# Reciprocals three tiles ahead of their additions, and GpSimd's offsets one tile ahead, in the memory turns of a small language model

## The chip, the cores and the metric

The kernel runs on the eight cores of one Trainium2 chip. Each core takes two of the sixteen sequences and runs the same program. The time is the device time of the slowest core in microseconds (us). The program is written with one instruction stream for each engine: TensorE (PE in the rows, its weight loads PEld), VectorE (DVE), ScalarE (ACT), GpSimd (POOL) and SyncE (SP). The streams meet only in semaphores.

## The reference, cut to what matters

A token embedding is followed by a state space layer, a product-key memory layer, a window attention and a mixture of eight experts. The change lies in the memory layer, which for each of 8 heads computes:

```
q = (x @ Wq).reshape(b, n, HEADS, DIM) * DIM ** (-0.5)
kv_scores, indices = _pk(x, Wq_pk, pk_keys)      # the 16 best of 64 x 64 key pairs, softmaxed
k = jnp.einsum('bnhk,bnhkd->bnhd', kv_scores, keys_table[ind])
v = jnp.einsum('bnhk,bnhkd->bnhd', kv_scores, values_table[ind])
sim = jnp.where(causal, jnp.einsum('bihd,bjhd->bhij', q, k), neg)
attn = jax.nn.softmax(sim, axis=-1)
out = jnp.einsum('bhij,bjhd->bhid', attn, v)
```

Nothing is gathered in the kernel. The 16 weights of a token are spread over all 4096 table rows (a weight of zero for a row that is not among the best), and the table of the head is multiplied by these weights on TensorE.

## The kernel before

**Turns and tiles.** The memory layer is 16 turns (N = 16, a head and a sequence each). A turn n is 32 tiles (JT = 32), one for each 128 rows of the head's table; g = 32 n + jp counts all tiles. Every engine's loop goes over n and jp and puts side jobs between the tiles by the number jp; what stands first in the loop is first in that engine's queue, and no engine leaves its order.

**One tile.** TensorE makes the pair scores of a tile (`pair_scores`, line 1037, three tiles ahead). ScalarE takes their exponent (`exps`, L1255). VectorE keeps it where the score is high enough (`weights`, L1448, one tile ahead). In three tiles of four ("split" tiles) ScalarE rounds the weights (`high_weights`, L1259) and GpSimd computes what the rounding left (`low_weights`, L982); four tiles later TensorE multiplies the table by them in three products (L1060, L1065, L1068). The fourth tile has one plain product in two passes (L1063). `pair_scores(g + 3)` waits for `weights(g - 1)`, because four banks of PSUM go round; `weights(g)` waits for the product of tile g - 6, because six buffers go round.

**Table work on VectorE.** In the turns 0 to 13 VectorE also rounds a part of the next head's table (`table_high`, the cast of L1361, in tiles 11, 19, 26 and 29) and takes the difference (`table_low`, L1367, in tiles 13, 25, 27 and 30). Both read and write SBUF only.

**The attention of the turn before** (m = n - 1) is spread over the tiles of turn n, four row blocks `it` with these places: `sim=9 + 4 * it, peak=10 + 4 * it, exp=12 + 4 * it, turn=13 + 4 * it, copy=14 + 4 * it, out=15 + 4 * it, add=16 + 4 * it`. TensorE makes the scores (`sim`), VectorE their maximum (`att_peak`, L1473), ScalarE the exponents and their row sums `rsum` (`att_exp`, L1286), TensorE transposes them (`prob_turn`, L1136), ScalarE copies them out of PSUM, TensorE multiplies by the values (`att_out`, L1149), and VectorE adds the result, scaled by the reciprocal of the row sum, to `h` (`att_add`: the reciprocal is L1479, the addition L1483). `prob_turn` of block it waits for the addition of block it - 1, whose bank it reuses.

**The next turn's ranking** lies in the same tiles: VectorE selects the best scores, GpSimd forms the candidates (`combine`, before tile 9) and the offsets (`offsets`: L958, L962, L964), VectorE adds the offsets in tile 21 (`bounded`, L1427, waits for L962), ScalarE halves the result in tile 23, VectorE takes the remainder there (`low`, L1435), and so on to the score pieces of the next turn.

Of the kernel before, what the change touches and what calls it, by code (L numbers as in the profile page):

```python
# [20 lines left out]
TT = S // P  # L21
# [69 lines left out]
def measure(nc, k, ch, g, to):  # L91

    norm, V = k["norm"], nc.vector
    rows = range(g * TT, (g + 1) * TT)
    for t in rows:
        ch.add(V.bn_stats(norm["six"][:, t, :], k["h"][:, t, :]))
    ch.wait()
    for t in rows:
        ch.add(V.bn_aggr(norm["mean_var"][:, t, :], norm["six"][:, t, :]))
    ch.wait()  # L100
    at = slice(g * TT, (g + 1) * TT)
    V.tensor_scalar(norm["var"][:, at], norm["mean_var"][:, at, 1], EPS, None, ALU.add).then_inc(norm["measured"], 1)
    ch.link(V.tensor_tensor(to[:, at, :], k["h"][:, at, :], bcast(norm["mean_var"][:, at, 0:1], [P, TT, D]), ALU.subtract))
# [17 lines left out]
def bcast(ap, shape):  # L121

    return ap.broadcast_to(shape)
# [681 lines left out]
def split(jp):  # L805

    return jp % GROUP < SPLIT
# [7 lines left out]
def memory_turns(nc, io, k, t):  # L815
# [14 lines left out]
    N = H * B  # L830
# [10 lines left out]
    with ExitStack() as c:  # L841
        def sb(name, shape, dt=F32):
            return c.enter_context(nc.sbuf_tensor(f"k_{name}", shape, dt))

        def sem(name):
            return c.enter_context(nc.semaphore(f"k_{name}"))
# [31 lines left out]
        rsum = sb("rsum", [P, TT])  # L878
        rinv = sb("rinv", [P, TT])
        s = {x: sem(x) for x in (  # L880
            "xturned", "xhigh", "xlow", "zpieces", "zinv", "finals", "pool", "scores", "sscopy", "ranked", "cands", "offsets",
            "tops", "zexp", "abready", "abturned", "hi", "lo", "pieces", "zready", "exp", "weight", "whigh", "vhigh", "wlow", "thigh",
            "tlow", "product", "kvcopy", "qready", "qcopy", "zrow", "zrcopy", "zbcast", "kready", "vproj", "vready",
            "sim", "peaked", "prob", "probt", "ptcopy", "attout", "added", "firstlow", "dve")}
# [6 lines left out]
        def order(m, it):  # L891

            return it if m < N - 1 else TT - 1 - it
# [38 lines left out]
        @block.sync  # L932
        def _(sp):
            for hd in range(2, H):
                sp.wait_ge(s["product"], (hd - 1) * B * JT)
                sp.dma_start(table[:, hd % 2].rearrange("p t d -> p (t d)"),
                             io["table"][:, hd * JT * P:(hd + 1) * JT * P]).then_inc(t["loaded"][hd % 2], 16)

        @block.gpsimd
        def _(pool):  # L940
            G = nc.gpsimd

            def combine(n):

                pool.wait_ge(s["ranked"], 2 * TT * (n + 1))
                G.tensor_tensor(under[:], best[:], bcast(best[:, :, :, 0:1], [P, 2, TT, TOPK]), ALU.subtract).then_inc(s["cands"], 1)
                pool.wait_ge(s["cands"], CANDS * n + 1)
                for a, m, cnt, at in RUNS:
                    o = cand[:, :, at:at + m * cnt].rearrange("p t (m c) -> p t m c", m=m)
                    G.tensor_tensor(o, bcast(under[:, 0, :, a:a + m].unsqueeze(3), [P, TT, m, cnt]),  # L950
                                    bcast(under[:, 1, :, 0:cnt].unsqueeze(2), [P, TT, m, cnt]), ALU.add).then_inc(s["cands"], 1)

            pch = Chain(pool, s["pool"])

            def offsets(n):

                pool.wait_ge(s["finals"], TT * (n + 1))
                pch.link(G.tensor_scalar(sm[:], final[:, :, TOPK - 1], -(1.0 + 2.0 ** -20), 2.0 ** -16, ALU.mult, ALU.add))  # L958
                if n:
                    pool.wait_ge(s["abready"], n)  # L960
                    pool.wait_ge(s["zexp"], n)
                G.tensor_scalar(shift[:, :, :, 1], bcast(sm[:].unsqueeze(2), [P, TT, 2]), CAP, -SHIFT, ALU.min, ALU.add).then_inc(s["offsets"], 1)  # L962
                pool.wait_ge(s["offsets"], n + 1)
                G.tensor_tensor(junk[:, 0], final[:], bcast(shift[:, :, 0, 1:2], [P, TT, TOPK]), ALU.add).then_inc(s["tops"], 1)  # L964

            def inverse_pieces(n):

                j = n % 2
                pool.wait_ge(s["zinv"], n + 1)
                if n >= 2:  # L970
                    pool.wait_ge(s["zrow"], n - 1)
                pch.link(G.tensor_copy(zp[:, j, 0], zi[:, j, :]))
                pch.link(G.tensor_tensor(zleft[:, 0], zi[:, j, :], zp[:, j, 0], ALU.subtract))
                pch.link(G.tensor_copy(zp[:, j, 1], zleft[:, 0]))
                pch.link(G.tensor_tensor(zleft[:, 1], zleft[:, 0], zp[:, j, 1], ALU.subtract))
                G.tensor_copy(zp[:, j, 2], zleft[:, 1]).then_inc(s["zpieces"], 1)

            def low_weights(g):

                high_ready(pool, g)  # L980
                r = g % RING
                G.tensor_tensor(wlow[:, r, :], wt[:, r, :], whigh[:, r, :].bitcast(F32), ALU.subtract).then_inc(s["wlow"], 1)  # L982

            combine(0)
            offsets(0)
            inverse_pieces(0)
            raw, high, low = half_table(t, 1)
            G.tensor_tensor(low, raw, high.bitcast(F32), ALU.subtract).then_inc(s["firstlow"], 1)
            for n in range(N):
                for jp in range(JT):  # L990
                    if n + 1 < N:
                        if jp == 9:
                            combine(n + 1)
                        if jp == 19:
                            offsets(n + 1)
                        if jp == 27:
                            inverse_pieces(n + 1)
                    if split(jp):
                        low_weights(n * JT + jp)
# [350 lines left out]
        def _(e):  # L1350
            V = nc.vector
            ch = Chain(e, s["dve"])
# [16 lines left out]
            done = {}  # L1369
# [98 lines left out]
            def att_peak(m, it):  # L1468
# [3 lines left out]
                e.wait_ge(s["sim"], 4 * m + i + 1)  # L1472
                V.tensor_reduce(peak[:, it:it + 1], places(m, it)[0][:, 0:w], AX.X, ALU.max, negate=True).then_inc(s["peaked"], 1)  # L1473

            def att_add(m, it):

                i = order(m, it)
                e.wait_ge(s["prob"], 4 * m + i + 1)
                ch.add(V.reciprocal(rinv[:, it:it + 1], rsum[:, it:it + 1]))  # L1479
                e.wait_ge(s["attout"], 4 * m + i + 1)  # L1480
                ch.wait()
                at = h[:, m % B * TT + it, :]
                V.scalar_tensor_tensor(at, places(m, it)[2][:, 0:D], rinv[:, it:it + 1], at, ALU.mult, ALU.add).then_inc(s["added"], 1)  # L1483

# [12 lines left out]
            for b in range(B):  # L1497
                at = slice(b * S, (b + 1) * S)
# [6 lines left out]
            for n in range(N):  # L1505
                m, ahead = n - 1, n + 1 < N
                for jp in range(JT):
                    if m >= 0:
                        if jp == 7:
                            scale_keys(m)  # L1510
                        if jp == 9:
                            scale_values(m)
                        for it, at in enumerate(ATT):
                            if jp == at["peak"]:
                                att_peak(m, it)
                            if jp == at["add"]:
                                att_add(m, it)
                    if ahead:
                        for step, i in STEPS.get(jp, ()):
                            step(n + 1, i)  # L1520
                    if n // B + 1 < H:
                        for i, (high_at, low_at) in enumerate(PART_AT):
                            if jp == high_at:
                                table_high(n // B + 1, n % B * PARTS + i)
                            if jp == low_at:
                                table_low(n // B + 1, n % B * PARTS + i)
                    if n * JT + jp + 1 < N * JT:
                        weights(n * JT + jp + 1)
                    if jp in VECTOR_HIGH:
                        high_weights(n * JT + jp)  # L1530
            scale_keys(N - 1)
            scale_values(N - 1)
            for it in reversed(range(TT)):
                att_peak(N - 1, it)
            measure(nc, k, ch, 0, k["normal"])
            for it in reversed(range(TT)):
                att_add(N - 1, it)
            e.wait_ge(s["added"], 4 * N)
            measure(nc, k, ch, 1, k["normal"])
# [584 lines left out]
```

## Time and profile before

| | us |
|---|---|
| median of 3 runs | 819.2 (817.64 to 829.43) |
| the profiled execution | 815.91 |
| its span on the slowest core | 814.1 (all cores 810.3 to 814.1) |

The span is counted from the first to the last instruction of a core, so that 1.8 us of the profiled execution lie around it. The median of the runs is 3.3 us above the profiled execution. A profile row gives the start in us from the span's start, the duration, the engine and the line, what is written and read, and in brackets the idle time of the engine before it with what ended it. Successive rows of one engine overlap a little, since an instruction begins while the one before drains.

### The profile page before, as it was taken

The numbers are of one execution on the slowest core, as the hardware profiler recorded it, in microseconds if no ns is written. First come the engines' busy times: TensorE is split into PE (matmuls) and PEld (weight loads), VectorE is DVE, ScalarE is ACT, GpSimd is POOL, SyncE is SP. The second block draws the span as 40 slices with busy tenths as digits, with TensorE's granted clock in tenths as the row PEclk, the third lists the DMA queues.
The fourth block names the chain that finished last, engine by engine and source line by source line (L and its number), as shares of the span: only waits on it lengthen the run. The fifth ranks groups of instructions, "written<-read, shape, count | busy, mean of one in ns | idle before, by whom it ended". The sixth has DMA issues, their size and how long they took to land. (4 is left out here: it accounts for less than half of the span.)

```text
span 814.1 us, 14488 instructions; the slowest of 8 cores (810.3 to 814.1 us)
## 1 busy us (share of the span) xinstructions
PE 768.9 (94%) x4200; PEld 537.7 (66%) x4200; DVE 704.5 (87%) x2018; ACT 663.0 (81%) x1348; POOL 600.1 (74%) x697
## 2 busy tenths in 40 slices
PE   7977789999999999999999999999999999998886
PEld 6937456767676767676767676767676767676565
DVE  7796679999999999999999999999999997756546
ACT  7623789999898999998989999989899999975541
POOL 1631698888888888888888888888888888863410
PEclk7799699999999999999999999999999999999989
DMA  9200000020002000200020002000200000000000
GB/s 231 89 1 1 1 1 0 1 105 1 2 1 104 2 1 2 104 2 1 2 104 1 1 1 104 1 1 2 104 1 1 1 1 2 1 0 2 1 1 14
DMA packets 4520, 20.23 MB, mean 25 GB/s; under 512 B 2207, under 2 KB 2790, under 8 KB 3386
## 3 DMA queue, kind: packets, MB, share of 16 engines
q1 hardware_dynamic: 4442, 19.30, 6.9%
q8 instruction: 35, 0.57, 0.3%
q14 instruction: 43, 0.35, 0.1%
HBM read 19.04 MB, written 0.26 MB: 24 GB/s over the span
## 5 line engine op out<-in xcount | busy, mean ns | idle before, releaser
L982 POOL TENSOR_TENSOR k_wlow<-k_w,k_whigh 128x512 fp32r<-128x512 f32 x384 | 493.9, 1309 | 83.5 <-ACT k_whigh L1259 83.4
L1448 DVE SCALAR_TENSOR_TENSOR k_w<-bank,k_ew 128x512 f32<-128x512 f32 x512 | 345.1, 679 | 23.5 <-PE bank L1068 14.0
L1255 ACT ACTIVATE k_ew<-bank 128x512 f32<-128x512 f32 x512 | 298.4, 596 | 9.9 <-PE bank L1037 7.4
L1259 ACT ACTIVATE k_whigh<-k_w 128x512 fp32r<-128x512 f32 x384 | 242.3, 631 | 41.2 <-DVE k_w L1448 38.5
L1060 PE MATMUL bank<-k_whigh,k_thigh 128*128 128x512 f32 x384 | 216.2, 563 | 4.0 <-ACT k_kvs L1271 3.6
L1037 PE MATMUL bank<-k_pieces,k_sel 128*128 128x512 f16 x512 | 198.8, 390 | 8.5 <-DVE k_w L1448 7.4
L1068 PE MATMUL bank<-k_wlow,k_thigh 128*128 128x512 f32 x384 | 154.9, 403 | 0.3 <-POOL k_wlow L982 0.3
L1065 PE MATMUL bank<-k_whigh,k_tlow 128*128 128x512 f32 x384 | 154.1, 401 | 0.0
L1063 PE MATMUL bank<-k_w,k_table 128*128 128x512 f32 x256 | 133.3, 602 | 0.0
L1037 PEld LDWEIGHTS bank<-k_pieces,k_sel 128*128 128x128 f16 x512 | 54.1, 106 | 92.6 <-issue 46.6
L1060 PEld LDWEIGHTS bank<-k_whigh,k_thigh 128*128 128x128 f32 x384 | 74.9, 195 | 26.9 <-issue 16.9
L1068 PEld LDWEIGHTS bank<-k_wlow,k_thigh 128*128 128x128 f32 x384 | 72.5, 189 | 16.5 <-POOL k_wlow L982 0.7
L1065 PEld LDWEIGHTS bank<-k_whigh,k_tlow 128*128 128x128 f32 x384 | 73.5, 191 | 9.6
L1149 PEld LDWEIGHTS bank<-k_vp,k_pt 128*128 128x128 f32 x300 | 53.4, 189 | 20.4 <-issue 14.3
L1367 DVE TENSOR_TENSOR k_tlow<-k_table,k_thigh 128x384 fp32r<-128x384 f32 x56 | 55.3, 987 | 0.0
L1361 DVE CAST k_thigh<-k_table 128x384 fp32r<-128x384 f32 x56 | 52.9, 944 | 0.0
L1149 PE MATMUL bank<-k_vp,k_pt 128*128 128x64 f32 x300 | 47.9, 249 | 0.0
L1063 PEld LDWEIGHTS bank<-k_w,k_table 128*128 128x128 f32 x256 | 45.8, 193 | 2.2
L1248 ACT ACTIVATE k_pieces<-bank 128x1024 f16<-128x1024 f16 x32 | 32.7, 1023 | 2.5 <-PE bank L1027 2.3
L1473 DVE TENSOR_REDUCE k_peak<-bank 128x1 f32<-128x128 f32 (+3 forms) x64 | 30.8, 483 | 2.0 <-PE bank L1121 1.8
L1286 ACT ACTIVATE k_pr<-bank,k_peak 128x128 f32<-128x128 f32 (+3 forms) x60 | 31.9, 532 | 0.0
L1102 PEld LDWEIGHTS bank<-k_wo,k_kvs 128*128 128x128 f32 x128 | 22.4, 190 | 13.1 <-DVE k_ks L1460 9.5
(303 smaller groups left out, 1127.1 us busy)
## 6 DMA issues: line engine op xcount, KB each, us to landing
k_table<-in_table SPq DMA_DIRECT2D x8, 2048.0 KB, 8.6
k_sel<-in_pair_sel SPq DMA_DIRECT2D x1, 512.0 KB
wtab<-in_w_tables SPq DMA_DIRECT2D x1, 288.0 KB, 3.1
bxcx<-in_ssm_bc SPq DMA_DIRECT2D x1, 256.0 KB, 3.0
wk<-in_wq_pk_keys SPq DMA_DIRECT2D x1, 256.0 KB, 5.0
out<-h SPq DMA_DIRECT2D x2, 128.0 KB, 2.0
e_w<-in_w SPq DMA_DIRECT2D x1, 130.0 KB
wq<-in_wq SPq DMA_DIRECT2D x1, 128.0 KB
```

Source lines behind the costliest of these rows:

```text
L982: G.tensor_tensor(wlow[:, r, :], wt[:, r, :], whigh[:, r, :].bitcast(F32), ALU.subtract).then_inc(s["wlow"], 1)
L1037: T.matmul(Z[jp % 4][:], sel[:, jp // (JT // 4) % 2, jp % (JT // 4), :], pieces[:, n % 2, jp // (JT // 4), :], start=True, stop=True).then ...
L1060: T.matmul(KV[:], thigh[:, hd % 2, at, :], whigh[:, r, :], start=first, stop=False)
L1063: T.matmul(KV[:], table[:, hd % 2, jp, :], wt[:, r, :], start=first, stop=end).then_inc(s["product"], 1)
L1065: T.matmul(KV[:], tlow[:, hd % 2, at, :], whigh[:, r, :], start=False, stop=False)
L1068: T.matmul(KV[:], thigh[:, hd % 2, at, :], wlow[:, r, :], start=False, stop=end).then_inc(s["product"], 1)
L1149: last = T.matmul(to[:, 0:D], turned[:, x * P:(x + 1) * P], vp[:, x, :], start=(x == 0), stop=(x == it))
L1255: A.activation(ew[:, g % 4, :], Z[g % 4][:], ACT.Exp).then_inc(s["exp"], 1)
L1259: A.activation(whigh[:, g % RING, :], wt[:, g % RING, :], ACT.Copy).then_inc(s["whigh"], 1)
L1361: V.tensor_copy(high, raw).then_inc(s["thigh"], 1)
L1367: V.tensor_tensor(low, raw, high.bitcast(F32), ALU.subtract).then_inc(s["tlow"], 1)
L1448: V.scalar_tensor_tensor(wt[:, g % RING, :], Z[g % 4][:], -SHIFT, ew[:, g % 4, :], ALU.is_ge, ALU.mult).then_inc(s["weight"], 1)
```

## The change

Three things change, all in the memory layer.

- The reciprocal leaves `att_add` and becomes `att_inverse`, called in the tile 13 + 4 it (the place `turn`), that is in the tiles 13, 17, 21 and 25; the addition stays in tile 16 + 4 it, and waits for its reciprocal by that instruction's own count instead of for everything that VectorE has counted so far.
- In the last turn's attention, after the loop, each reciprocal is issued ahead of the addition of the block before.
- GpSimd's `offsets(n + 1)` are issued at tile 18 instead of 19, ahead of `low_weights` of tile 18.

```
-                        if jp == 19:
+                        if jp == 18:
                             offsets(n + 1)
...
+            def att_inverse(m, it):
+
+                e.wait_ge(s["prob"], 4 * m + order(m, it) + 1)
+                done["rinv", it] = ch.add(V.reciprocal(rinv[:, it:it + 1], rsum[:, it:it + 1]))
+
             def att_add(m, it):
 
-                i = order(m, it)
-                e.wait_ge(s["prob"], 4 * m + i + 1)
-                ch.add(V.reciprocal(rinv[:, it:it + 1], rsum[:, it:it + 1]))
-                e.wait_ge(s["attout"], 4 * m + i + 1)
-                ch.wait()
+                e.wait_ge(s["attout"], 4 * m + order(m, it) + 1)
+                ch.after(done["rinv", it])
                 at = h[:, m % B * TT + it, :]
...
+                            if jp == at["turn"]:
+                                att_inverse(m, it)
...
+            att_inverse(N - 1, TT - 1)
             for it in reversed(range(TT)):
+                if it:
+                    att_inverse(N - 1, it - 1)
                 att_add(N - 1, it)
```

## Rows read from the trace of the kernel before

**Rows 1.** The page's first part: busy time and share of each engine.

```profile
PE 768.9 (94%) x4200; PEld 537.7 (66%) x4200; DVE 704.5 (87%) x2018; ACT 663.0 (81%) x1348; POOL 600.1 (74%) x697
```

**Rows 2.** Windows: turns 1, 7, 14; stretch, length, busy, clock, DMA.

```profile
125.39:165.49 40.10, 39.83 (x210) 27.75 (x208) 37.45 (x109) 37.02 (x78) 34.91 (x40) 1.00 0.00 1
...
367.28:407.65 40.37, 39.53 (x207) 27.38 (x205) 38.65 (x110) 36.95 (x77) 34.60 (x40) 1.00 0.00 1
649.80:689.62 39.82, 39.46 (x204) 27.03 (x203) 34.46 (x104) 37.32 (x78) 33.88 (x41) 1.00 0.00 1
```

**Rows 3.** Timeline of TensorE, pair scores of tile 3, turn 7, then turn 1.

```profile
369.72 1.02 PE L1063 MATMUL bank<-k_w,k_table 128*128 128x512 f32 x2
371.05 0.39 PE L1037 MATMUL bank<-k_pieces,k_sel 128*128 128x512 f16 x1 [0.31 <-DVE k_w L1448]
...
127.81 1.02 PE L1063 MATMUL bank<-k_w,k_table 128*128 128x512 f32 x2
128.67 0.38 PE L1037 MATMUL bank<-k_pieces,k_sel 128*128 128x512 f16 x1
```

**Rows 4.** Timeline of VectorE, tiles 25 to 30 of turn 7.

```profile
401.71 1.25 DVE L1367 TENSOR_TENSOR k_tlow<-k_table,k_thigh 128x384 fp32r<-128x384 f32 x1
...
406.88 0.15 DVE L1479 RECIPROCAL k_rinv<-k_rsum 128x1 f32<-128x1 f32 x1
407.14 0.28 DVE L1483 SCALAR_TENSOR_TENSOR h<-bank,k_rinv,h 128x64 f32<-128x64 f32 x1
...
407.94 1.27 DVE L1361 CAST k_thigh<-k_table 128x384 fp32r<-128x384 f32 x1
409.13 0.68 DVE L1448 SCALAR_TENSOR_TENSOR k_w<-bank,k_ew 128x512 f32<-128x512 f32 x1
409.73 1.04 DVE L1367 TENSOR_TENSOR k_tlow<-k_table,k_thigh 128x384 fp32r<-128x384 f32 x1
```

**Rows 5.** Timeline of GpSimd, tiles 24 and 28 of turn 7.

```profile
401.26 1.28 POOL L982 TENSOR_TENSOR k_wlow<-k_w,k_whigh 128x512 fp32r<-128x512 f32 x1 [1.25 <-ACT k_whigh L1259]
...
407.70 1.29 POOL L982 TENSOR_TENSOR k_wlow<-k_w,k_whigh 128x512 fp32r<-128x512 f32 x1 [0.24 <-ACT k_whigh L1259]
```

**Rows 6.** Timeline of core 7, turn 0, tiles 25 and 26, VectorE and GpSimd.

```profile
119.59 0.53 DVE L1367 TENSOR_TENSOR k_tlow<-k_table,k_thigh 128x384 fp32r<-128x384 f32 x1
...
119.61 1.65 POOL L982 TENSOR_TENSOR k_wlow<-k_w,k_whigh 128x512 fp32r<-128x512 f32 x1 [0.91 <-ACT k_whigh L1259]
...
121.56 1.46 DVE L1361 CAST k_thigh<-k_table 128x384 fp32r<-128x384 f32 x1
...
121.52 1.28 POOL L982 TENSOR_TENSOR k_wlow<-k_w,k_whigh 128x512 fp32r<-128x512 f32 x1 [0.27 <-ACT k_whigh L1259]
```

**Rows 7.** Timeline of VectorE, tile 29 of turn 0.

```profile
125.11 0.34 DVE L1361 CAST k_thigh<-k_table 128x384 fp32r<-128x384 f32 x1
```

**Rows 8.** Timeline of turn 1, tiles 13 to 19: VectorE, GpSimd, TensorE.

```profile
143.39 1.44 DVE L1367 TENSOR_TENSOR k_tlow<-k_table,k_thigh 128x384 fp32r<-128x384 f32 x1
...
143.13 1.28 POOL L982 TENSOR_TENSOR k_wlow<-k_w,k_whigh 128x512 fp32r<-128x512 f32 x1
...
147.60 0.15 DVE L1479 RECIPROCAL k_rinv<-k_rsum 128x1 f32<-128x1 f32 x1
147.86 0.28 DVE L1483 SCALAR_TENSOR_TENSOR h<-bank,k_rinv,h 128x64 f32<-128x64 f32 x1
...
148.20 0.44 PE L1136 MATMUL bank<-ident,k_pr 128*128 128x128 f32 x2 [0.27 <-DVE h L1483]
```

**Rows 9.** Timeline of turn 9, tile 13: VectorE, then GpSimd.

```profile
466.76 0.54 DVE L1367 TENSOR_TENSOR k_tlow<-k_table,k_thigh 128x384 fp32r<-128x384 f32 x1
...
466.78 1.67 POOL L982 TENSOR_TENSOR k_wlow<-k_w,k_whigh 128x512 fp32r<-128x512 f32 x1
```

**Rows 10.** Timeline of VectorE, tiles 21 and 23 of turn 7.

```profile
396.02 0.70 DVE L1427 SCALAR_TENSOR_TENSOR bank<-bank,k_shift 128x512 f32<-128x512 f32 x1 [0.19 <-POOL k_shift L962]
...
399.03 0.89 DVE L1435 TENSOR_TENSOR k_halves<-bank,k_halves 128x512 f16<-128x512 f32 x2 [0.35 <-ACT k_halves L1243]
```

## The prediction

> **What bounds the kernel now.** I read the page's busy shares first: TensorE 94%, VectorE 87% [rows 1]. That says TensorE, but not where it still waits, so I cut the memory turns into windows of one turn each, from the pair scores of tile 0 to those of the next turn. Turn 7 takes 40.37 us at a granted clock of 1.00 (the 2.4 GHz level) and stands for the turns 2 to 13, which differ from it by at most 0.02; turn 1 takes 40.10 and turn 14 39.82 [rows 2]. The two differences are the size of what can be won in a turn.
>
> Then I walked TensorE's timeline through turn 7. From tile 12 to tile 31 its matmuls follow one another at their usual spacing; what VectorE does late there costs nothing by itself. The wait lies at the turn's start: the pair scores of tile 3 stand 1.33 us behind the plain product in turn 7, but 0.86 us in turn 1, and the row names VectorE's weights as what ended it [rows 3]. So 0.47 us of each of the turns 2 to 14 are lost because VectorE comes late out of the turn before. Why it is late is seen in its own timeline: in the tiles 25 to 30 its table work takes 1.04 to 1.27 us an instruction [rows 4], while the same cast takes 0.34 us in turn 0 [rows 7]. Laid beside GpSimd's rows, the long ones all end a fixed time after the GpSimd instruction that was running: the difference of tile 25 ends at 402.96, 0.42 after the low weights' 402.54, the cast of tile 29 at 409.21, 0.22 after 408.99 [rows 4, 5]. VectorE's table work and GpSimd's work on SBUF exclude one another, and who comes second waits for the whole of the first.
>
> **Part by part.** *Reciprocal, tile 28 to 25.* Before, the reciprocal starts at 406.88 and the addition, which waits for it, at 407.14 [rows 4]. Without it the addition starts at 406.88: 0.26 us won in VectorE's queue. The cast of tile 29 then starts at 407.94 - 0.26 = 407.68. GpSimd's low weights of tile 28 start at 407.70 [rows 5], and that doesn't move: they follow ScalarE's rounding, which follows the weights of tile 28, ahead of the addition. So VectorE comes 0.02 us first where it came 0.24 us second. This is the step on which all hangs. In turn 0 of core 7 both orders are seen with GpSimd idle before: VectorE first by 0.02 took 0.53 us undisturbed, and GpSimd's instruction grew from 1.28 to 1.65; VectorE second by 0.04 took 1.46 [rows 6]. I take it that it wins: the cast takes 0.34 instead of 1.27 [rows 7], and the weights of tile 30 start at 407.68 + 0.34 - 0.08 = 407.94 (0.08 is the usual overlap, as 409.21 to 409.13 in [rows 4]) instead of 409.13. The difference of tile 30 then waits for GpSimd's lengthened instruction, at the latest 407.70 + 1.65 = 409.35, and ends by 409.77 instead of 410.77: the weights of tile 31 come at least 1.0 us earlier, and 0.47 are needed. The wait of [rows 3] goes.
>
> The Trainium skill, page "Perfetto Trace Analysis", section "GPSIMD Engine Instruction", warns to "treat a GPSIMD instruction's span in a hardware profile as unreliable", since eight processors start on their own and the row's start is that of one read. By it a lead of 0.02 us could not be read from the rows at all and the sum would be the 819 us of the first rival; against it, both contests of core 7 went as the starts say, 0.02 and 0.04 us apart [rows 6].
>
> *What is late next.* Turn 1 shows a turn whose predecessor did not come late: turn 0 has no attention, its cast of tile 29 took 0.34 [rows 7], and turn 1 has no wait at tile 3 [rows 3]. It wins more than that 0.47 at its start (the copy of the products comes earlier too), yet it is only 0.27 shorter than turn 7 [rows 2], because it loses in tile 19: VectorE, being early, issues the difference of tile 13 after GpSimd has begun (143.39 against 143.13), takes 1.44 instead of 0.54 [rows 8, 9], does its addition of block 0 late, and the transposes of block 1, which wait for that addition, idle 0.27 us by the row [rows 8]. Every turn from 2 on will be such a turn. But there the change helps again: the addition now starts at 147.60 instead of 147.86 [rows 8], and TensorE with it, 0.26 us. So a turn takes 40.10 - 0.26 = 39.84.
>
> *Reciprocal, tile 24 to 21.* 0.26 won, 0.07 paid for the reciprocal now in tile 25 (0.15 less the overlap of 0.08): the difference of tile 25 starts at 401.52 instead of 401.71, still behind GpSimd's 401.26, and ends with it as before [rows 4, 5]. Worth nothing. *Reciprocals now in 13 and 17:* 0.07 each; tile 13's is hidden behind GpSimd's instruction in a turn like turn 1, tile 17's by the addition that got shorter. All four read sums that ScalarE makes one tile earlier in its loop; VectorE is behind it there, so they put no wait ahead of the weights that queue behind them. *Offsets:* `bounded` stops waiting 0.19 us for GpSimd [rows 10]. What comes next on VectorE, `low` in tile 23, waits for ScalarE's halves, which stand in ScalarE's queue behind an exponent that waits for TensorE; so nothing, from 0 to -0.19 x 14 = -2.7 us if that queue moved. The low weights of tile 18 come later by the offsets' three short instructions, but are read four tiles on, when TensorE is at that product; with that cover gone the three, under 1 us together, would stand in each turn. *The last attention:* its reciprocals already lie in the wait for TensorE; 0 to -0.3.
>
> *Sum.* Turn 1: 0.26. Turns 2 to 13: 40.37 - 39.84 = 0.53 each, 6.4. Turn 14 has no table work, so nothing to lose in tile 13: the 0.27 by which turn 1 is shorter and what turn 1 loses in tile 19 (0.27 by the row, about 0.45 with the shorter spacing of matmuls), 0.7 in all. Turn 15 follows a turn without table work and is as before. Together 7.3 us, bounds 3.5 (turns like turn 1 as it stands, without the earlier addition) and 9.4 (0.7 in every turn). The profiled execution goes from 815.9 to 808.6, its span from 814.1 to 806.8; the median of the runs, 3.3 above it, from 819.2 to 812.
>
> **The rivals.** *GpSimd keeps the lock in tile 29.* Then the cast ends when it did, the 0.26 us are absorbed as in tile 25, and nothing moves: 819. For it speaks that 0.02 us is all there is; against it [rows 6]. *Slower, by tile 13:* if tile 29 is lost, the turns stay as they are, and the reciprocal of block 0 comes ahead of the difference of tile 13. In turn 9 VectorE is first there by 0.02 us (466.76 to 466.78 [rows 9]); with 0.07 more in front it comes second, ends at 466.78 + 1.28 + 0.42 = 468.48 instead of 467.30, and the addition of block 0, 1.18 - 0.26 later, holds up TensorE as in turn 1, some 0.45 us. By the same two rows of each turn, six of the turns 2 to 13 stand like turn 9, and the others have more room than the reciprocal takes. 6 x 0.45 = 2.7: 822. It decides as soon as the reciprocal takes longer than the room. *More than forecast:* GpSimd, whose low weights also come earlier in a turn that starts on time, gets out of the way in tile 13; 0.7 x 13 = 9.4: 810.
>
> **How the numbers follow.** Forecast 0.64 (809 to 816); no gain 0.13; slower by tile 13 0.11; more 0.12. The range 808 to 821 leaves out most of the slower case. Two per cent, about what a measurement of this kernel tells from no change, is 16 us, and no case reaches it: faster 0.03, same 0.95, slower 0.02.
>
> **What would show it.** Right: the cast of tile 29 at 0.34 to 0.4 us in the turns 1 to 13, no wait at the pair scores of tile 3, turns of 39.8 us, the difference of tile 13 at 1.4. `bounded` without its wait is certain and worth nothing. Wrong at the first step: the cast still at 1.27 and turns of 40.36. Wrong at the second: the cast short, but turns above 40.1 because a later wait in the tiles 13 to 23 eats it. The prediction fails upwards only if VectorE's delays in tile 13 reach TensorE in more than one place.

## The result and the profile after

The kernel after takes 810.65 us in the median of 22 runs, the kernel before 818.08 in as many on the same chips: a ratio of 0.9914, with a 95% interval of 0.9893 to 0.9936. That is 7 us or 0.9%, inside the range, 1.35 below the predicted 812, and under the 2% bound. A few runs of either kernel, two of the 22 after, found one half of the chip at a lower clock; the ratio leaves them out. The span of the profiled execution falls from 814.1 to 808.3 us. In the rows of the kernel after the reciprocal is L1478 and the addition L1485; the other lines are those of before.

The page's busy shares answer to [rows 1]: TensorE does the same work in a shorter span, and VectorE's busy time falls by 5.7 us although it has the same 2018 instructions. Only a part of that is blocked time that went: by the pages' lines the casts of L1361 take 35.6 us instead of 52.9, but the differences of L1367 take 70.0 instead of 55.3. Most of the blocked time has moved from the one to the other.

```profile
PE 768.1 (95%) x4200; PEld 537.6 (67%) x4200; DVE 698.8 (86%) x2018; ACT 657.8 (81%) x1348; POOL 601.5 (74%) x697
```

The windows of turns of the kernel after, answering to [rows 2] (stretch, length, busy time of each engine, granted clock, DMA): turns 0, 1, 2, 6, 7 and 14 of its slowest core.

```profile
85.85:124.65 38.80, 34.31 (x139) 19.65 (x140) 30.78 (x92) 32.62 (x61) 33.60 (x35) 0.84 0.00 1
124.65:164.82 40.17, 40.08 (x210) 27.59 (x208) 38.31 (x108) 37.03 (x78) 35.27 (x43) 1.00 0.00 1
164.82:206.11 41.29, 40.35 (x210) 27.63 (x209) 38.52 (x110) 36.92 (x78) 34.95 (x40) 1.00 0.16 52
325.83:365.63 39.80, 39.80 (x209) 27.74 (x208) 37.88 (x110) 36.98 (x78) 34.86 (x40) 1.00 0.14 54
365.63:405.58 39.95, 39.47 (x207) 27.38 (x205) 38.13 (x110) 36.63 (x77) 34.81 (x40) 1.00 0.01 1
646.37:685.43 39.06, 39.06 (x204) 27.17 (x203) 33.23 (x104) 37.10 (x78) 34.09 (x41) 1.00 0.00 1
```

The turns 2 to 13 now come in two lengths, 39.80 and 39.95 (39.84 was forecast), turn 14 at 39.06. Two things are unlike the forecast: turn 1 didn't become shorter (40.17, before 40.10), and a few turns, like turn 2 here, take 41.3. What the forecast didn't touch at all is turn 0: 38.80 here, and 41.16 on the profiled core of before.

```profile
84.23:125.39 41.16, 35.47 (x138) 20.80 (x139) 30.87 (x92) 33.12 (x61) 34.33 (x39) 0.80 0.00 1
```

The start of a turn, TensorE at the pair scores of tile 3 in turn 7 (start, duration, engine, line): they stand 0.86 us behind the plain product, no wait is named, and it is the distance that only turn 1 had in [rows 3], where turn 7 had 1.33.

```profile
368.05 1.02 PE L1063 MATMUL bank<-k_w,k_table 128*128 128x512 f32 x2
368.91 0.38 PE L1037 MATMUL bank<-k_pieces,k_sel 128*128 128x512 f16 x1
```

VectorE in the tiles 25 to 30 of turn 7, answering to [rows 4], and below it GpSimd's low weights of the tiles 24 and 28, answering to [rows 5].

```profile
399.33 0.15 DVE L1478 RECIPROCAL k_rinv<-k_rsum 128x1 f32<-128x1 f32 x1
...
399.47 1.42 DVE L1367 TENSOR_TENSOR k_tlow<-k_table,k_thigh 128x384 fp32r<-128x384 f32 x1
...
404.82 0.27 DVE L1485 SCALAR_TENSOR_TENSOR h<-bank,k_rinv,h 128x64 f32<-128x64 f32 x1
...
405.61 0.34 DVE L1361 CAST k_thigh<-k_table 128x384 fp32r<-128x384 f32 x1
...
406.47 1.04 DVE L1367 TENSOR_TENSOR k_tlow<-k_table,k_thigh 128x384 fp32r<-128x384 f32 x1
```

```profile
399.19 1.28 POOL L982 TENSOR_TENSOR k_wlow<-k_w,k_whigh 128x512 fp32r<-128x512 f32 x1 [1.57 <-ACT k_whigh L1259]
...
405.64 1.45 POOL L982 TENSOR_TENSOR k_wlow<-k_w,k_whigh 128x512 fp32r<-128x512 f32 x1 [0.23 <-ACT k_whigh L1259]
```

The cast starts at 405.61, 0.03 ahead of GpSimd's 405.64, and takes 0.34 instead of 1.27; GpSimd's instruction grows, to 1.45 from 1.29. On all eight cores this cast takes 0.34 to 0.35 in the turns 1 to 13. In tile 25 the difference still comes second (399.47 against 399.19) and ends with GpSimd, as forecast.

The same turn in the tiles 13 to 19, answering to [rows 8], VectorE's difference and the addition of block 0, GpSimd's instruction in tile 13, and TensorE's transposes of block 1 behind the matmul that precedes them:

```profile
383.67 1.53 DVE L1367 TENSOR_TENSOR k_tlow<-k_table,k_thigh 128x384 fp32r<-128x384 f32 x1
...
387.97 0.27 DVE L1485 SCALAR_TENSOR_TENSOR h<-bank,k_rinv,h 128x64 f32<-128x64 f32 x1
```

```profile
383.51 1.27 POOL L982 TENSOR_TENSOR k_wlow<-k_w,k_whigh 128x512 fp32r<-128x512 f32 x1
```

```profile
387.84 0.40 PE L1068 MATMUL bank<-k_wlow,k_thigh 128*128 128x512 f32 x1
388.30 0.44 PE L1136 MATMUL bank<-ident,k_pr 128*128 128x128 f32 x2
```

So the second half of the exchange took place too: the difference comes second, 383.67 against 383.51, and takes 1.53 (0.54 in [rows 9]). TensorE's transposes start 0.46 behind the matmul ahead of them; without any loss it is 0.23 (the row is with the last experiment). So this contest still costs a turn 0.2 to 0.4 us, as the experiment that removes it shows.

### The profile page after: what moved, and what is told of

Read it like the earlier page. It is cut to its first block and busy times, and to the rows that moved or that the text cites. A ratio compares the mean times of both kernels' runs of the same rounds, so it can differ in the third digit from the quotient of the medians.

```text
span 808.3 us, 14488 instructions; the slowest of 8 cores (802.5 to 808.3 us)
## 1 busy us (share of the span) xinstructions
PE 768.1 (95%) x4200; PEld 537.6 (67%) x4200; DVE 698.8 (86%) x2018; ACT 657.8 (81%) x1348; POOL 601.5 (74%) x697
## 5 line engine op out<-in xcount | busy, mean ns | idle before, releaser
L1255 ACT ACTIVATE k_ew<-bank 128x512 f32<-128x512 f32 x512 | 302.8, 603 | 13.2 <-PE bank L1037 12.2
L1367 DVE TENSOR_TENSOR k_tlow<-k_table,k_thigh 128x384 fp32r<-128x384 f32 x56 | 70.0, 1250 | 0.0
L1361 DVE CAST k_thigh<-k_table 128x384 fp32r<-128x384 f32 x56 | 35.6, 636 | 1.1 <-DMA k_table<-in_table 1.1
```

The lines of the kernel that those rows point to most:

```text
L1255: A.activation(ew[:, g % 4, :], Z[g % 4][:], ACT.Exp).then_inc(s["exp"], 1)
L1361: V.tensor_copy(high, raw).then_inc(s["thigh"], 1)
L1367: V.tensor_tensor(low, raw, high.bitcast(F32), ALU.subtract).then_inc(s["tlow"], 1)
```

## The experiments

Theory L (lock): the gain of the turns comes from one contest, the cast of tile 29 against GpSimd's low weights of tile 28; whatever brings VectorE there first removes the wait at tile 3, whatever doesn't gives nothing. The contest of tile 13 then decides how much of that is left, and only there can another reciprocal count. Rival S (sum): the removed 0.26 us waits of VectorE add up, and each early reciprocal gives its part. Times are medians; a ratio is to the kernel before in the same set of runs, with its 95% interval.

**The last block's reciprocal alone.** The kernel before, with the reciprocal of block 3 in tile 25 and the others left with their additions.

```
+            EARLY = (3,)
...
             def att_add(m, it):
...
+                if m == N - 1 or it not in EARLY:
+                    att_inverse(m, it)
...
-                ch.wait()
+                ch.after(done["rinv", it])
...
+                            if jp == at["turn"] and it in EARLY:
+                                att_inverse(m, it)
```

> The kernel before, in which only the last row block's reciprocal moves (tile 28 to 25); offsets and the other three as before. Lock theory (VectorE's cast of tile 29 gets the shared access to SBUF ahead of GpSimd): the cast takes 0.34 us in the turns 1 to 13, no wait at tile 3, but without the early reciprocal of block 0 the addition in tile 16 holds TensorE up longer; turns of 40.1, about 3.5 us faster than before (ratio 0.996). Rival theory (the waits removed from VectorE's full queue simply add up): 0.26 - 0.07 a turn, 2.7 us, with the cast still at 1.27.

Measured: 814.46, ratio 0.9956 (0.9937 to 0.9975), 3.6 us. The cast of tile 29 takes 0.34 to 0.35, the wait at tile 3 is gone, and an undisturbed turn takes 40.09 or 40.24. One reciprocal in four gives half of the whole gain, and it gives it at the place that L names. Rival S had 2.7 us here, which the interval doesn't exclude; it is the cast, short where S left it at 1.27, that speaks against S in this run. (The edit also has every addition wait for its own reciprocal by count, as in the kernel after.)

**The other three alone.** The same edit with `EARLY = (0, 1, 2)`.

> The kernel before, in which the reciprocals of the blocks 0, 1 and 2 move and the last one stays in tile 28; offsets as before. Lock theory: the cast of tile 29 stays at 1.27 us, nothing is won at tile 3; 0 to 2.7 us slower, since the reciprocal in tile 13 makes the difference there come second in about half of the turns (1.0 to 1.003). Rival (waits add up): 0.26 a turn from tile 24, 3.6 us faster (0.996).

Measured: 820.89, ratio 1.0039 (1.0018 to 1.0061): slower. VectorE at tile 29 of turn 7, with GpSimd behind it in the list:

```profile
410.51 0.15 DVE L1480 RECIPROCAL k_rinv<-k_rsum 128x1 f32<-128x1 f32 x1
410.77 0.28 DVE L1490 SCALAR_TENSOR_TENSOR h<-bank,k_rinv,h 128x64 f32<-128x64 f32 x1
...
411.57 1.27 DVE L1361 CAST k_thigh<-k_table 128x384 fp32r<-128x384 f32 x1
```

```profile
411.34 1.29 POOL L982 TENSOR_TENSOR k_wlow<-k_w,k_whigh 128x512 fp32r<-128x512 f32 x1 [0.23 <-ACT k_whigh L1259]
```

The cast is 0.23 us second and takes 1.27, TensorE keeps its wait at tile 3, and six of the turns 2 to 13 are longer than before. Turn 5 is one of them, 40.84 us; there the reciprocal of block 0 has made the difference of tile 13 come second, 306.60 against 306.55, at 1.66 us.

```profile
287.79:328.63 40.84, 40.38 (x209) 27.55 (x207) 39.04 (x110) 37.22 (x78) 34.78 (x40) 1.00 0.00 1
```

```profile
306.60 1.66 DVE L1367 TENSOR_TENSOR k_tlow<-k_table,k_thigh 128x384 fp32r<-128x384 f32 x1
```

```profile
306.55 1.29 POOL L982 TENSOR_TENSOR k_wlow<-k_w,k_whigh 128x512 fp32r<-128x512 f32 x1
```

This is the slower rival of the prediction as it stands there: six turns of 0.45, 822 from 819. Measured are six turns of 0.49 more (40.85 against 40.36; two of them lose more, at a landing of the table as it is met below) and 3.0 us in all. Three waits of VectorE are removed and the kernel loses, where S had 3.6 us won: S falls.

**First and last.** `EARLY = (0, 3)`.

> The kernel before, in which the reciprocals of the blocks 0 and 3 move; 1 and 2 and the offsets as before. Lock theory: the whole gain, 7 us (0.991), turns of 39.8 to 40.0. Rival (waits add up): as with the last block alone, 2.7 us.

Measured: 810.98, ratio 0.9920 (0.9893 to 0.9946), turns of 39.81 and 39.95. These are the turns of the change without the reciprocals in the tiles 17 and 21. Block 0's early reciprocal, harmful alone, is worth 0.28 a turn once tile 29 is won (40.09 to 39.81): the difference of tile 13 is second anyway, and the addition of block 0 no longer waits for its reciprocal. So of the 0.47 us that the change wins in a turn from 2 to 13, 0.20 come with the place of the cast and the rest with block 0.

**The cast one tile earlier.** The kernel before with no reciprocal moved; the cast of tile 29 goes to tile 28, ahead of GpSimd's instruction.

```
-    PART_AT = ((11, 13), (19, 25), (26, 27), (29, 30))
+    PART_AT = ((11, 13), (19, 25), (26, 27), (28, 30))
```

> The kernel before with nothing but the cast of tile 29 issued in tile 28, ahead of one weights instruction; all reciprocals, waits and offsets as before. Lock theory: the cast then starts about 0.3 us ahead of GpSimd's low weights and takes 0.34 us; turns of 40.1, 3.5 us faster (0.996). Rival (waits add up): nothing is removed, no change (1.000).

Measured: 813.97, ratio 0.9951 (0.9931 to 0.9970), the same as with the last reciprocal alone, and turns of 40.09 and 40.25. VectorE in that tile of turn 7:

```profile
406.76 0.28 DVE L1483 SCALAR_TENSOR_TENSOR h<-bank,k_rinv,h 128x64 f32<-128x64 f32 x1
406.96 0.35 DVE L1361 CAST k_thigh<-k_table 128x384 fp32r<-128x384 f32 x1
```

```profile
407.32 1.29 POOL L982 TENSOR_TENSOR k_wlow<-k_w,k_whigh 128x512 fp32r<-128x512 f32 x1 [0.23 <-ACT k_whigh L1259]
```

The reciprocal stands where it stood, the addition still waits for it, and the gain is there, with no wait at tile 3 in any turn: what was won was the place of the cast, not the reciprocal's wait. This settles L against S.

**How much lead it takes.** The kernel after, with one or two reciprocals more ahead of the addition in tile 28, written to a spare tile that nobody reads; each pushes the cast later.

```
             def att_add(m, it):
 
+                if it == TT - 1 and m < N - 1:
+                    for i in range(2):
+                        ch.add(V.reciprocal(spare[:, 2 * (m % 2) + i:2 * (m % 2) + i + 1], rsum[:, it:it + 1]))
```

One more (the same without the loop):

> The changed kernel with one more reciprocal of 128 numbers (0.07 us of VectorE's queue) in tile 28, ahead of the addition; what it writes is read by nobody. Lock theory: the cast of tile 29 starts some 0.05 us after GpSimd instead of 0.02 before it, takes 1.27 again, and nearly all of the 7 us are gone: 0.998 to 1.004 of the kernel before. Rival (waits add up): 0.07 x 13 = 0.9 us are given back, 0.9925 of before.

Measured: 810.13, ratio 0.9900 (0.9880 to 0.9920): nothing is lost, against what was expected. In turn 7 the cast starts behind GpSimd's row and still isn't blocked:

```profile
404.98 0.35 DVE L1362 CAST k_thigh<-k_table 128x384 fp32r<-128x384 f32 x1
```

```profile
404.95 1.52 POOL L983 TENSOR_TENSOR k_wlow<-k_w,k_whigh 128x512 fp32r<-128x512 f32 x1 [0.24 <-ACT k_whigh L1260]
```

In all 104 contests of this kernel (13 turns, 8 cores) the cast's row starts 24 to 33 ns after GpSimd's, and in all of them it takes 0.34 to 0.35. So the 0.02 us on which the prediction rested were a margin of some 0.05.

Two more:

> The changed kernel with two more reciprocals of 128 numbers in tile 28 (one put the cast's start 0.025 to 0.03 us behind GpSimd's, and it still came first). Lock theory: with two it starts 0.09 us behind, comes second, takes 1.27 us, and the gain is gone; as with the first three blocks alone, 1.000 to 1.005 of the kernel before. Rival (waits add up): some 1.8 us given back, 0.993.

Measured: 820.19, ratio 1.0015 (0.9991 to 1.0040): the whole gain is gone, in the same turn 7 with the cast 0.09 us behind, at 1.41 us, and TensorE waiting at tile 3 as in [rows 3]. In all 104 contests the cast starts 84 to 91 ns behind and takes 1.41 to 1.43.

```profile
409.56 1.41 DVE L1362 CAST k_thigh<-k_table 128x384 fp32r<-128x384 f32 x1
```

```profile
409.47 1.28 POOL L983 TENSOR_TENSOR k_wlow<-k_w,k_whigh 128x512 fp32r<-128x512 f32 x1 [0.24 <-ACT k_whigh L1260]
```

```profile
372.83 0.39 PE L1038 MATMUL bank<-k_pieces,k_sel 128*128 128x512 f16 x1 [0.32 <-DVE k_w L1449]
```

Some 0.06 us more of VectorE, once a turn, separate 810 from 820. Nothing else in the program differs between the two kernels but the width of the spare tile.

**The offsets.** The kernel before with the offsets at tile 18 alone, and the kernel after with them back at 19.

```
-                        if jp == 19:
+                        if jp == 18:
                             offsets(n + 1)
```

> The kernel before with the offsets alone one tile ahead. Lock theory: the wait of 0.19 us in tile 21 goes and nothing else, 1.000. Rival (waits add up): 0.19 x 14 = 2.7 us, 0.997.

> The changed kernel with the offsets back at tile 19. Lock theory: as the changed kernel, 0.991. If the offsets had a share in it: up to 2.7 us less gained, 0.995.

Measured: 816.87 and a ratio of 0.9983 (0.9963 to 1.0004) for the offsets alone; 811.37 and 0.9916 (0.9892 to 0.9940) for the change without them. By the times of the slowest core they are worth nothing that could be told from none. But each run also has the span of every core, and their mean scatters less: 811.0 us over the 12 runs with the offsets alone, 813.2 over the 25 runs of the kernel before in that set. That is 2.2 less, with a 95% interval of 1.6 to 2.7, and the traces show it in one turn. The turns 2 to 13 are unchanged by them (40.34 to 40.40 where no landing of a table, see below, disturbs them), but turn 0, from the start of its pair scores to those of turn 1, has a mean over the eight cores of 39.9 us (38.7 to 41.2) in the kernel before, and of 38.0 (37.1 to 39.2) with the offsets early. In the list of waits of the kernel before, the line for `bounded` has 14 waits (in us: total, times, longest):

```profile
DVE bank L1427 <- POOL k_shift L962: 5.0, 14, 1.9
```

Twelve of them are the 0.19 us of the turns 2 to 13, and with the reciprocals early these are gone without the offsets too. The longest is turn 0's, where GpSimd comes late; the early offsets cut it to 0.67. What hangs on it is seen by TensorE's waits there, in the kernel before,

```profile
115.49 0.39 PE L1037 MATMUL bank<-k_pieces,k_sel 128*128 128x512 f16 x1 [1.42 <-DVE k_w L1448]
...
117.73 1.03 PE L1027 MATMUL bank<-k_ident,k_halves 128*128 128x128 f16 x8 [0.99 <-DVE k_halves L1435]
```

and in the kernel after:

```profile
116.04 0.50 PE L1068 MATMUL bank<-k_wlow,k_thigh 128*128 128x512 f32 x1 [0.60 <-POOL k_wlow L982]
...
118.05 0.62 PE L1027 MATMUL bank<-k_ident,k_halves 128*128 128x128 f16 x8 [0.43 <-DVE k_halves L1435]
```

Windows of 2 us behind them (the granted clock is the number ahead of the last two), first before, then after:

```profile
118.00:120.00 2.00, 2.00 (x12) 1.56 (x9) 1.52 (x5) 1.70 (x3) 1.09 (x2) 0.50 0.04 8
120.00:122.00 2.00, 2.00 (x14) 1.34 (x13) 1.43 (x2) 1.89 (x4) 1.73 (x2) 0.75 0.00 0
```

```profile
118.00:120.00 2.00, 1.95 (x15) 1.55 (x16) 2.00 (x5) 1.42 (x3) 2.00 (x3) 1.00 0.03 8
120.00:122.00 2.00, 2.00 (x17) 1.36 (x16) 2.00 (x5) 2.00 (x5) 2.00 (x2) 1.00 0.00 0
```

Before, TensorE idles 1.42 and 0.99 us in close succession, and the clock then granted is 0.50, the 1.2 GHz level, for about 3 us. After, it idles 0.60 and 0.43, and the clock stays at 1.00, on all eight cores. The two waits don't bring the low clock every time: of the 48 cores in the six kernels with late offsets (before, the reciprocal experiments, the moved cast, the change without offsets) 27 show it there, 7 of 8 in the kernel before; of the 56 cores in the seven kernels with early offsets none does.

The cores also differ in a stretch at 0.50 around the start of turn 0, 6.8 us on some and 13.7 or more on others, so only cores with the same stretch can be compared. With 6.8 us, turn 0 on core 1 and on core 4 of the kernel before, then on core 0 of the kernel after:

```profile
83.76:123.41 39.65, 33.45 (x138) 19.62 (x139) 31.01 (x92) 33.09 (x61) 34.41 (x39) 0.87 0.00 1
84.77:123.44 38.67, 32.33 (x138) 18.61 (x139) 30.75 (x92) 32.60 (x61) 33.68 (x35) 0.91 0.00 1
85.20:122.65 37.45, 32.43 (x138) 18.60 (x138) 30.82 (x92) 32.51 (x61) 33.65 (x35) 0.91 0.00 1
```

Core 4 is the one whose clock stayed at 1.00 behind the waits, core 1 one of those where it fell. So the low clock costs 1.0 us and the longer waits 1.2, and the early offsets win both. In all thirteen kernels the cores with this stretch lie in three groups: 39.6 to 39.8 with the low clock, 38.7 without it, 37.0 to 37.5 with early offsets.

This also decides turn 1. Where the clock stays up, VectorE comes earlier into turn 1: in the kernel before, core 4 has the difference of tile 13 first, 0.02 us ahead and at 0.54, and a turn of 39.69, and all eight cores with the offsets alone are like it. The early reciprocal of block 0 then makes it just second, 0.03 to 0.04 behind and at 1.65 to 1.67, and the turn takes 40.17. Where the clock falls it is second by 0.26 without that reciprocal and by 0.32 with it, and the turn goes from 40.10 to 39.82, the 0.28 that were forecast. With the reciprocals alone four cores have the one and four the other, here core 0, whose clock stayed up, and core 6, where it fell:

```profile
123.26:163.44 40.18, 40.09 (x209) 27.59 (x207) 38.31 (x108) 37.06 (x78) 35.41 (x43) 1.00 0.00 1
127.15:166.97 39.82, 39.82 (x210) 27.74 (x209) 37.59 (x109) 36.94 (x78) 34.76 (x40) 1.00 0.00 1
```

**The contest of tile 13.** The kernel after, with the table work of the tiles 11 and 13 moved to 10 and 11, where GpSimd forms the candidates.

```
-    PART_AT = ((11, 13), (19, 25), (26, 27), (29, 30))
+    PART_AT = ((10, 11), (19, 25), (26, 27), (29, 30))
```

> The changed kernel with the table work of the tiles 11 and 13 moved to 10 and 11, where GpSimd runs its short candidate instructions. Lock theory: both take 0.35 to 0.6 us instead of 0.4 and 1.4 to 1.5, TensorE's idle time in the tiles 18 and 19 goes (0.25 to 0.35 a turn), turns of 39.6 to 39.7, 3 to 4 us faster than the changed kernel, 0.987 of before. If GpSimd is still at its low weights there: no gain over the changed kernel, or up to 1 us a turn lost.

Measured: 809.65, ratio 0.9894 (0.9868 to 0.9921), 1.0 us less than after where 3 to 4 were expected. An undisturbed turn takes 39.59 to 39.62, 0.2 to 0.4 less than after, and the difference 0.54 to 0.55. But several turns are disturbed: on the profiled core turn 2 takes 44.07, and the list of waits names the landing of the next head's table (total, times, longest):

```profile
DVE k_thigh L1361 <- DMA k_table<-in_table: 3.5, 3, 2.5
```

The kernel after has the same wait, which is what makes its turns of 41.3, as the next experiment shows:

```profile
DVE k_thigh L1361 <- DMA k_table<-in_table: 1.1, 2, 0.8
```

The table of a head is one transfer of 2 MB, issued early in an even turn, when the head two before it, whose buffer it takes, has been multiplied out, and takes 8.3 to 9.6 us from issue to landing on the profiled core of the kernel after. The cast of tile 11 wants it about then. Before, three cores of eight already waited for it in one turn each; after, with VectorE earlier, three cores lose 1.5 us (41.30 against 39.81) in one or two turns each.

**The transfer in two halves.** The kernel after; each half of a table is fetched as soon as the products have left that half, the first one half a turn earlier than before, and the cast of tile 11 waits for the first half alone.

```
-                sp.wait_ge(s["product"], (hd - 1) * B * JT)
-                sp.dma_start(table[:, hd % 2].rearrange("p t d -> p (t d)"),
-                             io["table"][:, hd * JT * P:(hd + 1) * JT * P]).then_inc(t["loaded"][hd % 2], 16)
+                for half, landed in enumerate((t["first"], t["loaded"])):
+                    at = half * JT // 2
+                    sp.wait_ge(s["product"], (hd - 1) * B * JT - (1 - half) * JT // 2)
+                    sp.dma_start(table[:, hd % 2, at:at + JT // 2].rearrange("p t d -> p (t d)"),
+                                 io["table"][:, (hd * JT + at) * P:(hd * JT + at + JT // 2) * P]).then_inc(landed[hd % 2], 16)
...
-                if q == 0:
+                if q == 0 and hd >= 2:
+                    e.wait_ge(t["first"][hd % 2], 16 * (hd // 2))
...
+                if q == (PARTS if hd >= 2 else 0):
                     e.wait_ge(t["loaded"][hd % 2], 16 * (hd // 2) + 16)
```

> The changed kernel in which a head's table comes in two transfers, the first half one half turn earlier. If the turns of 41.3 us (turn 2, 6 or 10, on some cores) come from the cast of tile 11 waiting for the whole table to land: none are left, 1.3 to 2 us faster than the changed kernel, 0.988 to 0.990 of before. If they come from GpSimd's low weights: they stay, 0.991.

> The same two transfers, and the table work of the tiles 11 and 13 in 10 and 11. Alone that move won 1.3 us, with turns of 39.6 but one to three turns of up to 44 with a wait for the table. If that wait is the table's landing: all turns from 2 to 13 at 39.6, 9 to 10 us faster than before, 0.987 to 0.989. If not: 0.989 to 0.990 as without the two transfers.

Measured: 806.73, ratio 0.9847 (0.9800 to 0.9895), for the halves; 803.99, ratio 0.9811 (0.9764 to 0.9859), for the halves with the table work in 10 and 11, four runs of each. Both won more than was expected: 3.9 us on the kernel after instead of 1.3 to 2, and 14 on the kernel before instead of 9 to 10. For the halves the mean span over the cores, in the median of the runs, fell only from 805.0 to 803.5; the rest goes with the slowest core, which stood 3.9 above that mean and now stands 1.4 above it, since a landing no longer holds up single cores. The other estimate holds what the turns 2 to 14 give, 10.5 by the traces, but not turn 0's 1.9 and turn 1's 0.4. In neither does a turn above 40.2 stand on any core behind turn 0, and the wait for the table is in no list. The best version's windows of turn 7 and turn 14, and TensorE's transposes in tile 19, now 0.23 behind the matmul ahead of them:

```profile
361.70:401.28 39.58, 39.16 (x207) 27.52 (x206) 37.73 (x110) 36.39 (x77) 34.91 (x40) 1.00 0.08 28
638.82:677.88 39.06, 39.06 (x204) 27.17 (x203) 33.24 (x104) 37.10 (x78) 34.13 (x41) 1.00 0.01 1
```

```profile
383.83 0.39 PE L1073 MATMUL bank<-k_wlow,k_thigh 128*128 128x512 f32 x1
384.06 0.38 PE L1141 MATMUL bank<-ident,k_pr 128*128 128x128 f32 x2
```

This version beats both kernels: its interval ends below where that of the change begins. It settles two things: the 41.3 turns are the table's landing, and what the turns of the kernel after still lose in tile 19 is the contest of tile 13.

## Why the prediction was right, point by point

- *What bounds it: the wait at tile 3, from VectorE's blocked table work.* Right. The distance went from 1.33 to 0.86, and moving nothing but the cast did it as well.
- *Reciprocal 28 to 25, the cast first by 0.02 us.* Right in mechanism and outcome: 0.03 ahead, 0.34 us. The price for GpSimd is 1.45, inside the bound of 1.65. The margin was misread, on the safe side: the prediction took an equal start for the edge, and where GpSimd has been idle VectorE wins up to 0.03 behind by the rows. The core 7 contest that it leaned on, lost by 0.04 [rows 6] (32 ns unrounded), lay hard on the true edge.
- *What is late next: tile 13.* Right: 1.37 to 1.54 in the turns 2 to 13 of the profiled core (1.44 taken), TensorE late in tile 19. It was shown as a cost by the experiment that removes it, 0.2 to 0.4 a turn.
- *Turns of 39.84, 0.53 less.* They are 39.80 and 39.95, on average 39.89: 0.47 less, 5.6 us in twelve turns instead of 6.4. The term missed that VectorE's place in tile 13 differs by 0.16 us between turns (1.37 or 1.53). Turn 14: 0.76 against 0.7.
- *Turn 1, 0.26.* Missed: 0.07 longer on the profiled cores. The difference of tile 13 was second in turn 1 already; the step took for granted that it would stay as second as it was, and it went from 1.44 [rows 8] to 1.66, because the early offsets shorten turn 0 and VectorE comes into turn 1 earlier. Where the clock fell in turn 0 as before, as on the profiled core without the offsets, the 0.28 are there (39.82).
- *Offsets, 0 taken.* This is the mis-sized term: 1.9 us in turn 0, inside its bounds of 0 to -2.7 but for another reason. The step that failed is "`bounded` stops waiting 0.19 us": that was turn 7's wait [rows 10], multiplied by 14, when one of the fourteen lasted 1.9 and stood where, on seven cores of eight, the clock fell behind it. Nor was "`bounded` without its wait" as certain as it was called: in turn 0 it keeps 0.67.
- *Reciprocals in 21 and 17 worth nothing.* Right: first and last alone give 810.98 and the same turns.
- *The landing of the table.* Not foreseen: 1.5 us in five turns of three cores. The mean over the cores of the stretch of turns 2 to 14 fell by 6.0 us, from 524.6 to 518.6, where a core without such turns has 517.7.
- *The sum.* 7.3 was forecast, 7.4 measured between the medians; that the time itself is 1.35 below 812 is mostly the median before, 818.08 over 22 runs and not 819.2. By the starts of the pair scores, as means over the eight cores of one execution each: turn 0 -1.8, turn 1 +0.1, turns 2 to 14 -6.0, together -7.6. The turns 1 to 14, for which 7.3 was forecast, gave 5.8. So the total is right partly by luck: turn 0's gain, not forecast, made up for turn 1 and the landings.

Two pages of the Trainium skill bear on the first point. "SBUF — State Buffer", section "Who interferes with whom", states that VectorE in a mode with two ports and GpSimd share a port pair as an exclusive lock, and that issue order decides who blocks for the whole instruction. In which mode the cast runs no trace shows; that the order decides, the trace bears out: second by 0.09, the cast takes 1.41, ending 0.22 after GpSimd's instruction; first, it takes 0.34. The other side fits less well: GpSimd then grows only from 1.28 to 1.45, by less than the 0.31 us that the cast still had to run. "Perfetto Trace Analysis", section "GPSIMD Engine Instruction", calls GpSimd's spans unreliable; here its rows told the order to some 0.03 us. The contest on which the prediction staked came out as they said, and the one kernel in which the rows gave the wrong order for that cast had them 24 to 33 ns apart.

It stays open why, behind the same two waits of TensorE in turn 0, some cores keep the clock at 1.00 and others don't; no run held the clock.

## What to carry to other kernels

When two engines block each other, don't count the instructions that were removed: find the contest, see from the starts who comes first and by how much, and price both orders, since an edit of 0.06 us can be worth 10. Then look where the other contests of the loop stand after it, for what is won in one may be lost in the next. Before a wait is priced by its usual size times its count, look at its longest one and at where that stands. A turn that gets shorter uses up the slack of transfers that are issued by its own progress, so the next thing to check is how long ahead of its use each one lands.

## What the runs showed of the hardware that was not expected

- The contest of VectorE and GpSimd has an edge of nanoseconds, and where it lies depends on who comes out of a wait. Over all kernels here, with GpSimd idle before, VectorE was first wherever its row started up to 31 ns behind GpSimd's, and second from 42 ns on; of three at 32 and 33 ns it won one. With neither idle, as in tile 13, it was first up to 1 ns behind and second from 22 ns on. Where VectorE had itself waited, for the table, and GpSimd had not, it was first only from 45 ns ahead, and second at 33 ns ahead.
- A second place costs the cast the more the closer it is: 1.46 us at 32 ns behind, 1.41 at 88, 1.27 at 0.24 us (always ending 0.21 to 0.22 us after GpSimd).
- Behind two close waits of TensorE, 1.4 and 0.99 us, the granted clock fell to 0.50 for about 3 us on 27 of 48 cores; behind waits of 0.60 and 0.43 it stayed at 1.00 on 56 of 56. One such fall cost 1.0 us.
- In the turns the 2 MB table lands 8.3 to 9.6 us after its issue (kernel after), a half of 1 MB 5.3 to 5.6 us after its own (the two halves), each on the profiled core.
